# Counting edges per chunk and source block in the first pass, placing them in one round among the products, and loading sum offsets without bounds tests

## The chip, the core and the metric

The kernel runs on one core of a Trainium2 chip: TensorE (PE) with its weight loads (PEld), VectorE (DVE), ScalarE (ACT), GpSimd (POOL), SyncE (SP), which here only issues DMAs, and 16 DMA engines. The metric is the time of one execution in microseconds on the device.

## The reference, cut to what matters

Four graph layers work one after the other on 6250 nodes with 64 features and 200000 edges sorted by `dst`, each followed by an add and a layer norm:

```
x = _layernorm(x + _L0_gnn_ref(x, W, src, dst, etype))      # segment_sum over dst of xw[etype, src]
x = _layernorm(x + _L1_gnn_ref(x, edge_index))              # mean over dst of x[src] + x[dst]
x = _layernorm(x + _L2_gnn_ref(x, edge_index, W1, b1, W2, b2))   # two gcn layers
x = _layernorm(x + _L3_gnn_ref(x, edge_index, edge_weight, edge_attr, ...))
# L3: h = silu([x[row], x[col], attr, d] @ ew1 + eb1); m = silu(h @ ew2 + eb2)
#     agg = segment_sum(m, row = src); upd = silu([x, agg] @ nw1 + nb1) @ nw2 + nb2; x + upd
```

Layers 0 to 2 sum by destination. Layer 3 sums its messages by source, so its edges have to be brought into another order.

## The kernel before, in words

Nodes are padded to NP = 6272 = NT x 128 with NT = 49 tiles ("blocks"). Edges are laid out as 128 partitions x KT = 1568, in NCH = 28 chunks of CH = 56 columns or NCE = 56 chunks of CE = 28. The stages run one after the other, each an `nc.Block()`, at whose end all engines meet.

`edge_lists` makes integer and bf16 lists from the edges (`dst_tile`, the keys) on VectorE while TensorE and ScalarE make the relation table.

`gather_pass(0)` is the first pass. For each of 28 chunks GpSimd issues 56 indirect DMAs (L583) that fetch rows of the relation table. VectorE then sums along the edges with 64 scans (L607). Beside this, from the third chunk on, each chunk makes two of the 52 tiles of the dense matrix `counts` (how many edges lead from source to destination): VectorE writes one-hot rows (`dve_counts`, L808, L812), TensorE multiplies them (L836), ScalarE copies the result to memory (L860). The loop `by_pairs` has two chunks in its body; GpSimd reuses a chunk's buffer when the scans of two chunks earlier are done.

`degrees` turns sums into node degrees and row numbers. `collect(0)` and `node_stage(0)` finish layer 0.

`product(l)` for l = 1, 2, 3 multiplies `counts` by the node features, which are split into three bf16 parts (L1090, L1092). SyncE loads one tile of `counts`, 1.6 MB, into one of four buffers (`tile_in`). TensorE does 49 matmuls per tile into one of four PSUM banks (L1055), and may start a tile when VectorE has reduced the tile four earlier (`product_sb`). VectorE reduces a bank (L1071) and combines it (L1075). `in_fours` unrolls four tiles in the loop body.

Among the tiles VectorE sorts edges by source block for layer 3. `bin_tiles` (L937, L938) makes the block number of each edge. In product 1 `count_bin` runs once per tile: a compare (L942), a scan over all 1568 columns (L944) and a copy (L950). Between products 1 and 2 `dve_bin_bases` (L977 to L1010) makes the start of each block in each of 8 parts of the edges, with two matmuls of `pe_bin_sums` in between. In products 2 and 3 `place_bin` runs every second tile: compare and scan as before, eight scaled adds (L957) and an add (L962).

`edge_tables` prepares tables; `edge_mlp` is the largest stage. For each of 56 chunks VectorE makes put addresses (`addresses`, first line L1540) and 28 rows of sums (`extend`, L1560); then GpSimd scatters the 28 columns to `slots` (L1524). From the fifth chunk on, a block of eight groups of already scattered slots is worked on beside each chunk: SyncE loads them, TensorE runs five steps per group (39 matmul records, L1662 to L1708), ScalarE four activations or copies, and VectorE makes one-hot rows of the source lane (`hot`, L1579) and adds four results per group into `agg` (`add`, L1594). The columns to which an add goes are read from `tile_row` into registers: `bins` (L1585) loads the eight offsets of two groups on VectorE before every second step, and `sources` (L1679) four offsets per group on TensorE. Both calls give `min_val` and `max_val`. VectorE's loop body holds two chunks. When all is scattered, some ten blocks are left, which run without `extend`. `finish` is the node update.

Of the kernel before, what the change touches and what calls it, by code (L numbers as in the profile page):

```python
# [24 lines left out]
P = 128  # L25
# [33 lines left out]
POS_BITS = 18  # L59
EPS = 1e-5  # L60
# [3 lines left out]
assert UPTO[-1] == NCE and all(g * GR * P >= n * CE * P + NT * (P - 1) - P + 1 for n, g in zip(PART_TURNS, PART_GROUPS))  # L64
# [5 lines left out]
def gnn_kernel(nc, x, src, dst, etype, dst_t, attr_rows, rel_w, gcn_w, bias_rows, ew1, we, ew2, hid_b,  # L70
# [5 lines left out]
    with ctx, nc.allow_non_contiguous_dma(reason="columns of the edge lists"):  # L76
# [53 lines left out]
        bin_f = sb("bin_f", [P, NT])  # L130
# [39 lines left out]
        TS = [sb(f"TS{b}", [P, 512], bf16) for b in range(2)]  # L170
        OT = [sb(f"OT{b}", [P, 512], bf16) for b in range(2)]
# [7 lines left out]
        cum = tail[:, KT // 2:KT // 2 + NT * NCE // 2].bitcast(mybir.dt.float16).rearrange("p (b n) -> p b n", n=NCE)  # L179
        AT = KT // 2 + NT * NCE // 2  # L180
        part_end, bin_base = (tail[:, AT + n * NPART * NT:AT + (n + 1) * NPART * NT].rearrange("p (h b) -> p h b", b=NT)
                              for n in range(2))
        tile_at = tail[:, AT + 2 * NPART * NT:AT + 2 * NPART * NT + 3 * NPART]
# [44 lines left out]
        def check_order():  # L228
# [4 lines left out]
            with block:  # L233
# [19 lines left out]
                def _(pool):  # L253
# [11 lines left out]
                    nc.gpsimd.iota(bin_f[:, :], pattern=[[1, NT]], base=0, channel_multiplier=0,  # L265
# [232 lines left out]
        def edge_lists():  # L498
# [3 lines left out]
            with block:  # L502
# [23 lines left out]
                def _(dve):  # L526
# [15 lines left out]
                    ch.link(nc.vector.tensor_scalar(part_i, src_i, 7, None, ALU.logical_shift_right))  # L542
                    ch.link(nc.vector.scalar_tensor_tensor(out=pair[:, :, 0], in0=dst_i, scalar=float(NT), in1=part_i,
# [25 lines left out]
        def gather_pass(l, table, index, flag=None):  # L569
# [3 lines left out]
            with block:  # L573
# [355 lines left out]
        bins_made, counted_bins, bin_sums = (sem(n) for n in ("bins_made", "counted_bins", "bin_sums"))  # L929
        run = xt[:, NP - KT:NP]  # L930

# [3 lines left out]
        def bin_tiles(dve):  # L935

            ch.link(nc.vector.tensor_scalar(run.bitcast(i32), src_i, 7, None, ALU.logical_shift_right))  # L937
            ch.link(nc.vector.tensor_copy(dst_tile, run.bitcast(i32)))  # L938

        def find_bin(b, n):  # L940

            nc.vector.tensor_scalar(hits, dst_tile, bin_f[:, ds(b, 1)], None, ALU.is_equal).then_inc(bins_made, 1)  # L942
            nc.vector.wait_ge(bins_made, n)
            nc.vector.tensor_tensor_scan(run, hits, hits, 0.0, ALU.add, ALU.max).then_inc(bins_made, 1)  # L944
            nc.vector.wait_ge(bins_made, n + 1)
# [7 lines left out]
        def place_bin(b):  # L953

            find_bin(b, b * 4 + (2 * NT + 1))
# [5 lines left out]
            nc.vector.wait_ge(bins_made, b * 4 + (2 * NT + 3))  # L961
            nc.vector.tensor_tensor(slot_f, slot_f, run, ALU.add).then_inc(bins_made, 1)  # L962
            nc.vector.wait_ge(bins_made, b * 4 + (2 * NT + 4))

        def pe_bin_sums(pe):
            n = NPART * NT
            pe.wait_ge(counted_bins, 1)
            nc.tensor.matmul(PS[4][:, 0:n], upto[:, :], run[:, 0:n], start=True, stop=True)
            nc.tensor.matmul(PS[5][:, 0:n], ones[:, :], run[:, 0:n], start=True, stop=True).then_inc(bin_sums, 1)

        def dve_bin_bases(dve):

            n = NPART * NT
            here, tiles_i, tiles, ends = (run[:, a * n:(a + 1) * n] for a in range(4))
            tiles_i = tiles_i.bitcast(i32)
            by_part = [v.rearrange("p (h b) -> p h b", b=NT) for v in (here, tiles, ends)]
            nc.vector.memset(slot_f, 0.0)  # L977
            for h in range(NPART):
                ins = nc.vector.tensor_copy(part_end[:, h, :], cum[:, :, UPTO[h] - 1])
            ch.link(ins)  # L980
            nc.vector.tensor_copy(by_part[0][:, 0, :], part_end[:, 0, :])
            nc.vector.tensor_tensor(by_part[0][:, 1:NPART, :], part_end[:, 1:NPART, :], part_end[:, 0:NPART - 1, :],
                                    ALU.subtract).then_inc(counted_bins, 1)
            dve.wait_ge(bin_sums, 1)
            ch.link(nc.vector.tensor_scalar(tiles_i, PS[5][:, 0:n], float(P - 1), None, ALU.add))
            ch.link(nc.vector.tensor_scalar(tiles_i, tiles_i, 7, None, ALU.logical_shift_right))
            ch.link(nc.vector.tensor_copy(tiles, tiles_i))
            for h in range(NPART):
                ins = nc.vector.tensor_tensor_scan(by_part[2][:, h, :], ones[:, 0:NT], by_part[1][:, h, :],
                                                   float(PART_TILE[h]), ALU.mult, ALU.add)  # L990
            ch.link(ins)
            ch.link(nc.vector.tensor_tensor(tiles, ends, tiles, ALU.subtract))
            base = bin_base.rearrange("p h b -> p (h b)")
# [18 lines left out]
        def product(l, values):  # L1012
# [25 lines left out]
            with block:  # L1038
# [9 lines left out]
                def _(pe):  # L1048
# [14 lines left out]
                    if l == 2:  # L1063
                        pe_bin_sums(pe)
# [878 lines left out]
```

## Time and profile before

| what | value |
|---|---|
| runs | median 6490.91 us of 3 (6487.25 to 6490.94) |
| profiled execution | 6493.01 us, its span 6491.1 us |
| mean granted TensorE clock | 0.789 |
| busy | TensorE 63%, VectorE 63%, ScalarE 36%, GpSimd 51% of the span |

The span is from the first to the last instruction of the profiled execution. Shares are means over stages of different kinds, so each stage is read by itself. "issue" names idle time in which an engine waited for nothing that the profile shows. Records with a q behind the engine (DVEq, PEldq) are those of its sequencer, such as register operations, and do not count as busy.

### The profile page before, as it was taken

Reading aid. Unit: us, or ns where it says so; the run is one execution under the profiler, and the core shown is the slowest. Engines: PE = TensorE matmul, PEld = TensorE weight load, DVE = VectorE, ACT = ScalarE, POOL = GpSimd, SP = SyncE. Lnnn points to the kernel's source line nnn. Section 1 sums busy time; section 2 is a strip of 40 time slices with the busy share of each in tenths; the row PEclk is TensorE's granted clock in tenths of the full one; section 3 lists DMA queues with packets and bytes.
Section 4 is the critical chain, followed back from the end, with each engine's and each line's share of the span. In section 5 each row is a group of like instructions: output and inputs, shape, how many; then the busy total and the mean of one; then the engine's idle time right before and its main releaser. Section 6 shows DMA issues by size and latency. Waiting matters only on the chain. (4 is left out here: it accounts for less than half of the span.)

```text
span 6491.1 us, 138327 instructions
## 1 busy us (share of the span) xinstructions
PE 4093.2 (63%) x33555; PEld 3062.8 (47%) x33556; DVE 4100.7 (63%) x15105; ACT 2305.5 (36%) x4845; POOL 3309.1 (51%) x3285
## 2 busy tenths in 40 slices
PE   6623333343333333848686219888888888889997
PEld 2411111111111113848685117777777777777886
DVE  1657777777777775989796335555555555555444
ACT  2143344444333330000001115455455454455554
POOL 0577777777777772000000576666666666666100
PEclk6556666666666665979797559999999999999998
DMA  6286666666666652848482345555555555555332
GB/s 227 67 301 235 233 220 217 225 219 217 223 228 232 232 186 103 331 156 316 173 313 78 123 148 188 170 184 184 183 184 188 170 180 183 181 177 176 99 87 69
DMA packets 547648, 1234.97 MB, mean 190 GB/s; under 512 B 203028, under 2 KB 243853, under 8 KB 510078
## 3 DMA queue, kind: packets, MB, share of 16 engines
q1 hardware_dynamic: 258268, 621.42, 28.8%
q10 hardware_dynamic: 160290, 406.74, 16.7%
q0 software_dynamic: 128608, 202.58, 10.1%
q14 instruction: 447, 3.66, 0.2%
q8 instruction: 35, 0.57, 0.0%
HBM read 617.24 MB, written 626.78 MB: 192 GB/s over the span
## 5 line engine op out<-in xcount | busy, mean ns | idle before, releaser
L1524 POOL DMA_INDIRECT slots<-wide_buf,key_flat x1568 | 1554.4, 991 | 807.0 <-issue 537.7
L583 POOL DMA_INDIRECT wide_buf<-rel_table,get_rows x1568 | 1632.4, 1041 | 553.5 <-issue 532.3
L836 PE MATMUL PS<-xt 128*128 128x392 bf16 x2496 | 727.5, 413 | 1243.5 <-DVE xt L812 1216.8
L836 PEld LDWEIGHTS PS<-xt 128*128 128x128 bf16 x2496 | 203.4, 109 | 1674.7 <-DVE xt L812 1552.6
L1560 DVE SCALAR_TENSOR_TENSOR wide_buf<-wide_buf,same 128x128 f32<-128x128 f32 x1567 | 544.1, 347 | 542.9 <-issue 538.1
L812 DVE TENSOR_SCALAR xt<-lane,key_rel 128x392 bf16<-128x392 f16 x2496 | 815.0, 327 | 0.0
L1055 PE MATMUL PS<-xt,wide_buf 128*128 128x192 bf16 x7203 | 634.3, 252 | 263.3 <-DVE xt L1090 159.6
L1055 PEld LDWEIGHTS PS<-xt,wide_buf 128*128 128x128 bf16 x7203 | 621.0, 143 | 277.6 <-DVE xt L1090 161.1
L1708 PE MATMUL PS<-xt 128*128 128x128 f32 x4024 | 605.1, 296 | 227.5 <-DVE cross L1594 223.2
L1579 DVE TENSOR_SCALAR xt<-key_flat,xt 128x128 f32<-128x128 bf16 x2012 | 582.7, 290 | 250.2 <-PE PS L1708 249.5
L607 DVE TENSOR_TENSOR_SCAN wide_buf<-PS,wide_buf 128x56 f32<-128x56 f32 x1792 | 402.8, 312 | 443.1 <-DMA wide_buf<-rel_table,get_rows 443.1
L1594 DVE TENSOR_TENSOR cross<-cross,PS 128x128 f32 x2012 | 566.3, 281 | 145.0 <-PE PS L1708 135.0
L860 ACT CAST node<-PS 128x392 bf16<-128x392 f32 x832 | 386.0, 480 | 723.4 <-PE PS L836 715.1
L1708 PEld LDWEIGHTS PS<-xt 128*128 128x128 f32 x4024 | 518.1, 201 | 260.6 <-DVE cross L1594 255.8
L1410 POOL DMA_INDIRECT q_starts<-wide_buf,start_row x49 | 59.7, 1219 | 1100.0 <-ACT wide_buf L1322 1085.4
L808 DVE TENSOR_SCALAR xt<-count_bf,key_flat 128x128 bf16<-128x128 bf16 x2496 | 609.9, 244 | 0.0
L1698 PE MATMUL PS<-ew_s,xt 128*128 128x128 f32 x4024 | 603.7, 295 | 0.0
L1759 ACT ACTIVATE xt<-PS 128x512 f32<-128x512 f32 x503 | 300.3, 597 | 759.4 <-PE PS L1698 759.4
L1698 PEld LDWEIGHTS PS<-ew_s,xt 128*128 128x128 f32 x4024 | 505.5, 197 | 118.8 <-issue 118.8
L846 ACT ACTIVATE xt<-count_bf,node 128x128 bf16<-128x128 bf16 x1568 | 477.7, 389 | 21.6 <-ACT node L860 20.7
L1685 PE MATMUL PS<-OT,node 128*128 128x128 bf16 x6036 | 450.1, 224 | 0.0
L1747 ACT ACTIVATE OT<-PS 128x512 bf16<-128x512 f32 x503 | 300.9, 598 | 414.0 <-PE PS L1669 413.8
(268 smaller groups left out, 5441.0 us busy)
## 6 DMA issues: line engine op xcount, KB each, us to landing
wide_buf<-counts SPq DMA_DIRECT2D x147, 1568.0 KB, 8.4
slots<-zeros ACTq DMA_DIRECT2D x28, 6656.0 KB
xt<-slots SPq DMA_DIRECT2D x503, 364.0 KB
q_starts<-zeros ACTq DMA_DIRECT2D x28, 3584.0 KB
wide_buf<-q_starts SPq DMA_DIRECT2D x56, 1792.0 KB
counts<-node ACTq DMA_DIRECT2D x52, 1568.0 KB
sums<-wide_buf SPq DMA_DIRECT2D x28, 1792.0 KB, 9.9
rel_table<-wide_buf ACTq DMA_DIRECT2D x49, 512.0 KB, 2.6
```

The source lines that it names most:

```text
L583: nc.gpsimd.indirect_dma_start(G[u][:, k, :], None, table, rows(get_rows[:, u, k:k + 1]))\
L808: ins = nc.vector.tensor_scalar(place_hot[b][:, j, :], count_bf[:, :], key_slot[:, q, w, 2 * j + 1:2 * j + 2], None, ALU.is_equal)
L812: ins = nc.vector.tensor_scalar(key_hot[b][:, j, :], lane[:, :], key_rel[:, w, j:j + 1], None, ALU.is_equal)
L836: ins = nc.tensor.matmul(PS[b][:, 0:WC], place_hot[b][:, j, :], key_hot[b][:, j, :], start=j == 0, stop=j == WJ - 1)
L846: ins = nc.scalar.activation(hot[b][:, k * P:(k + 1) * P], count_bf[:, :], ACT.Sign, bias=place_off[:, ds(c * CH + (s * HB + k), 1)])
L1055: ins = nc.tensor.matmul(PS[s][:, 0:PARTS * F], bufs[s].rearrange("p (d s) -> p s d", s=NT)[:, k, :], parts[:, k, :, :].rearrange("p a f - ...
L1524: nc.gpsimd.indirect_dma_start(slots, rows(put_at[:, u, k:k + 1]), RB[u][:, k, :], None)\
L1560: nc.vector.scalar_tensor_tensor(out=RB[v][:, k, 0:H], in0=above, scalar=same[:, ds(c * CE + k, 1)], in1=QD[v][:, k, :], op0=ALU.mult, op1 ...
L1579: ins = nc.vector.tensor_scalar(hot_rows[k % 2][:, tile_cols(j)], next_bf, lane_of[k % 4][:, j:j + 1], None, ALU.is_equal)
L1594: nc.vector.tensor_tensor(agg[:, ds(at, P)], agg[:, ds(at, P)], AP[k % 2][:, tile_cols(j)], ALU.add)\
L1698: ins = nc.tensor.matmul(Z2[k % 2][:, tile_cols(j)], h1[k % 2][:, tile_cols(j)], ew2_s[:, :], start=False, stop=j == GR - 1)
L1708: ins = nc.tensor.matmul(AP[k % 2][:, tile_cols(j)], hot_rows[k % 2][:, tile_cols(j)], msg[k % 2][:, tile_cols(j)], start=True, stop=True)
```

## The change

Counting is taken out of product 1. `edge_lists` now also makes `src_tile`, the source block of each edge, in a place of its own. In the first pass, from the third chunk on, each chunk does two calls of a new `count_bin` on VectorE between `dve_counts` and the wait for the gather: a compare and one reduce over the 28 columns of each of the 56 small chunks (52 bins, of which 49 exist). `degrees` makes from this the counts per part (`dve_part_counts`, eight reduces), two matmuls (`pe_bin_sums`) and two copies out of PSUM (`dve_take_sums`). `dve_bin_bases` moves into product 1, between `own_part` and the first tile. `place_bin` is as before, but runs at every third tile of all three products (17, 16 and 16 bins; the seventeenth after product 1's last tile), and the loops of SyncE, TensorE and VectorE there have twelve tiles in their body instead of four. In `edge_mlp` the two register loads lose their limits and have the runtime test of them left out.

```diff
@@ edge_lists
                     ch.link(nc.vector.tensor_scalar(part_i, src_i, 7, None, ALU.logical_shift_right))
+                    nc.vector.tensor_copy(src_tile, part_i)
@@ gather_pass, vector
                         if l == 0:
                             dve_counts(dve, i, u, c, first)
+                            if not first:
+                                for n in range(2):
+                                    count_bin(dve, i * 4 + (2 * u + n - 4))
@@
-        def count_bin(b):
-
-            find_bin(b, b * 2 + 1)
-            nc.vector.tensor_copy(cum[:, ds(b, 1), :].rearrange("p o n -> p (o n)"),
-                                  run.rearrange("p (n k) -> p n k", k=CE)[:, :, CE - 1])
+        def match_bin(dve, b, n):
+
+            nc.vector.tensor_scalar(hits, src_tile, bin_f[:, ds(b, 1)], None, ALU.is_equal).then_inc(bins_made, 1)
+            dve.wait_ge(bins_made, n)
+
+        def count_bin(dve, b):
+
+            match_bin(dve, b, b * 2 + 1)
+            with nc.allow_low_precision(reason="whole numbers up to CE"):
+                nc.vector.tensor_reduce(in_bin[:, ds(b, 1), :].rearrange("p o n -> p (o n)"),
+                                        hits.rearrange("p (n k) -> p n k", k=CE), AX.X, ALU.add).then_inc(bins_made, 1)
+            dve.wait_ge(bins_made, b * 2 + 2)
...
+        def dve_part_counts(dve):
+
+            here = run_parts[0].rearrange("p (h b) -> p h b", b=NT)
+            for h in range(NPART):
+                ins = nc.vector.tensor_reduce(here[:, h, :], in_bin[:, 0:NT, (UPTO[h - 1] if h else 0):UPTO[h]], AX.X, ALU.add)
+            ins.then_inc(bin_counts, 1)
...
+        def dve_take_sums(dve):
+            dve.wait_ge(bin_sums, 1)
+            nc.vector.tensor_copy(run_parts[1], PS[4][:, 0:NB])
+            nc.vector.tensor_copy(run_parts[2], PS[5][:, 0:NB])
...
-            def in_fours(eng, body):
-                for s in range(4):
+            def in_twelves(eng, body):
+                for s in range(12):
                     body(0, s, s, True)
-                with eng.Fori(1, NT // 4) as i:
-                    for s in range(4):
-                        body(i, s, i * 4 + s, False)
-                body(NT // 4, 0, NT - 1, False)
+                with eng.Fori(1, NT // 12) as i:
+                    for s in range(12):
+                        body(i, s, i * 12 + s, False)
+                body(NT // 12, 0, NT - 1, False)
@@ product, vector
-                        if l == 1:
-                            count_bin(t)
-                        elif s % 2 == 0 and (first or not isinstance(i, int)):
-                            place_bin(i * 2 + (s // 2 + 24 * (l - 2)))
-                        elif l == 3 and isinstance(i, int) and i:
-                            place_bin(NT - 1)
+                        if s % 3 == 2:
+                            place_bin(dve, i * 4 + (s // 3 + FIRST_BIN))
...
                         own_part(dve, l)
-                        in_fours(dve, tile)
+                        if l == 1:
+                            dve_bin_bases(dve)
+                        in_twelves(dve, tile)
+                        if l == 1:
+                            place_bin(dve, PLACE[0] - 1)
...
-                    if l == 1:
-                        bin_tiles(dve)
-                    elif l == 2:
-                        dve_bin_bases(dve)
@@ degrees, tensor: pe_bin_sums(pe) at the end; vector:
+                    dve_part_counts(dve)
                     dve.wait_ge(doubled, 1)
...
                     nc.vector.tensor_scalar(cross[:, :], cross[:, :], last_dst[:, 0:1], goes_out[:, 0:1],
                                             ALU.is_equal, ALU.mult)
+                    dve_take_sums(dve)
@@ edge_mlp, bins (VectorE); sources (TensorE) alike
                         return nc.values_load_multi_w_load_instructions(
-                            tile_row[:, ds((m * BLOCK + k) * GR, n * GR)], engines=[nc.vector.engine], min_val=0,
-                            max_val=NP - P)[1]
+                            tile_row[:, ds((m * BLOCK + k) * GR, n * GR)], engines=[nc.vector.engine],
+                            skip_runtime_bounds_check_because=IN_RANGE)[1]
```

## Rows read from the trace of the kernel before

**Rows 1.** The page: busy tenths in 40 slices of the span.

```profile
PE   6623333343333333848686219888888888889997
DVE  1657777777777775989796335555555555555444
```

**Rows 2.** The page's groups: busy us, mean ns, idle before, releaser.

```profile
L583 POOL DMA_INDIRECT wide_buf<-rel_table,get_rows x1568 | 1632.4, 1041 | 553.5 <-issue 532.3
L607 DVE TENSOR_TENSOR_SCAN wide_buf<-PS,wide_buf 128x56 f32<-128x56 f32 x1792 | 402.8, 312 | 443.1 <-DMA wide_buf<-rel_table,get_rows 443.1
```

**Rows 3.** TensorE's timeline, start of each product: start us, us, idle before.

```profile
2566.74 62.56 PE L1055 MATMUL PS<-xt,wide_buf 128*128 128x192 bf16 x735 [98.00 <-DVE xt L1090]
2891.41 46.20 PE L1055 MATMUL PS<-xt,wide_buf 128*128 128x192 bf16 x539 [28.38 <-DVE xt L1090]
3213.73 47.14 PE L1055 MATMUL PS<-xt,wide_buf 128*128 128x192 bf16 x539 [33.20 <-DVE xt L1090]
```

**Rows 4.** VectorE's timeline in and between the three products.

```profile
2546.70 0.98 DVE L937 TENSOR_SCALAR xt<-src_dt 128x1568 int32<-128x1568 int32 x1 [6.41 <-PEq L884]
...
2828.36 0.21 DVE L950 CAST wide_buf<-xt 128x56 f16<-128x56 f32 x1
...
2857.17 1.36 DVE L977 MEMSET row_idx<- 128x1568 f32 x1 [6.17 <-PEq L884]
...
2871.56 1.38 DVE L1008 TENSOR_REDUCE wide_buf<-wide_buf 128x24 f32<-128x1176 bf16 x1
...
2960.82 0.62 DVE L942 TENSOR_SCALAR wide_buf<-src_dt,bin_f 128x1568 bf16<-128x1568 bf16 x1
...
2969.90 0.36 DVE L1071 TENSOR_REDUCE node<-PS 128x192 f32 x1 [0.25 <-DVE row_idx L962]
...
2971.39 0.62 DVE L942 TENSOR_SCALAR wide_buf<-src_dt,bin_f 128x1568 bf16<-128x1568 bf16 x1
...
3152.79 0.28 DVE L1075 SCALAR_TENSOR_TENSOR node<-node,dinv 128x64 f32<-128x64 f32 x1
...
3484.39 1.79 DVE L962 TENSOR_TENSOR row_idx<-row_idx,xt 128x1568 f32<-128x1568 f32 x1
```

**Rows 5.** VectorE's timeline in the edge MLP.

```profile
3886.13 0.18 DVE L1540 TENSOR_SCALAR key_flat<-row_idx 128x28 int32<-128x28 int32 x1 [12.21 <-DMA slots<-wide_buf,key_flat]
...
5008.27 0.35 DVE L1560 SCALAR_TENSOR_TENSOR wide_buf<-wide_buf,same 128x128 f32<-128x128 f32 x1 [2.46 <-issue]
...
5028.62 0.18 DVE L1540 TENSOR_SCALAR key_flat<-row_idx 128x28 int32 x1 [5.84 <-issue]
...
5923.97 0.18 DVE L1540 TENSOR_SCALAR key_flat<-row_idx 128x28 int32 x1
```

**Rows 6.** GpSimd's timeline in the edge MLP: two chunks, 28 issues each.

```profile
4982.53 0.96 POOL L1524 DMA_INDIRECT slots<-wide_buf,key_flat  x1 [8.59 <-DVE wide_buf L1560]
...
5020.50 0.97 POOL L1524 DMA_INDIRECT slots<-wide_buf,key_flat  x1 [1.85 <-issue]
...
5057.18 1.05 POOL L1524 DMA_INDIRECT slots<-wide_buf,key_flat  x1 [0.30 <-issue]
```

**Rows 7.** Sequencer records: L1585 in two chunks (5028.6 to 5114.5), L1679 overall; ns min/median/max.

```profile
L1585 DVEq FUSED_REGOPS  x72: 57/183/190, 5030.0 to 5102.7; - x72
L1585 DVEq SEQ_ASSERT  x64: 23/23/23, 5031.1 to 5102.9; - x64
...
L1679 PEldq FUSED_REGOPS  x2500: 46/146/157, 3855.6 to 6419.3; - x193
```

**Rows 8.** TensorE's timeline in the edge MLP, after VectorE's loop has turned.

```profile
5035.95 1.43 PE L1708 MATMUL PS<-xt 128*128 128x128 f32 x5 [6.63 <-DVE cross L1594]
```

**Rows 9.** Windows: PE, PEld, DVE, ACT, POOL busy; clock, DMA share, GB/s.

```profile
5038.00:5042.00 4.00, 4.00 (x16) 2.79 (x14) 2.35 (x11) 0.60 (x1) 3.09 (x4) 0.50 0.45 127
...
6040.00:6420.00 380.00, 376.65 (x3438) 315.84 (x3436) 162.58 (x797) 207.54 (x351) 0.00 (x0) 1.00 0.29 83
```

**Rows 10.** A window of product 1, while TensorE ran free.

```profile
2596.00:2604.00 8.00, 8.00 (x100) 8.00 (x99) 7.28 (x10) 0.00 (x0) 0.00 (x0) 1.00 0.98 395
```

More of the change, by code:

```diff
@@ L59 @@
 POS_BITS = 18
+NBINS = 2 * (NCH - 2)
 EPS = 1e-5
@@ L63 @@
 assert NCH % 2 == 0 and NCE % 2 == 0 and NH % 2 == 1
-assert UPTO[-1] == NCE and all(g * GR * P >= n * CE * P + NT * (P - 1) - P + 1 for n, g in zip(PART_TURNS, PART_GROUPS))
+assert NBINS >= NT and UPTO[-1] == NCE and all(g * GR * P >= n * CE * P + NT * (P - 1) - P + 1 for n, g in zip(PART_TURNS, PART_GROUPS))
 assert NGROUPS * GR <= TA and P * TA <= 1 << POS_BITS and TA * W % (NCH * 512) == 0
@@ L169, in gnn_kernel @@
         put_at = key_flat[:, 320:320 + 2 * CE].bitcast(i32).rearrange("p (u k) -> p u k", u=2)
-        TS = [sb(f"TS{b}", [P, 512], bf16) for b in range(2)]
-        OT = [sb(f"OT{b}", [P, 512], bf16) for b in range(2)]
+        bits = sb("bits", [P, 4 * 512], bf16)
+        TS, OT = ([bits[:, (2 * a + b) * 512:(2 * a + b + 1) * 512] for b in range(2)] for a in range(2))
+        src_tile = bits[:, 0:KT]
         key_rel = sb("key_rel", [P, WT, WJ])
@@ L960, in place_bin @@
             ins.then_inc(bins_made, 1)
-            nc.vector.wait_ge(bins_made, b * 4 + (2 * NT + 3))
+            dve.wait_ge(bins_made, done + 3)
             nc.vector.tensor_tensor(slot_f, slot_f, run, ALU.add).then_inc(bins_made, 1)
-            nc.vector.wait_ge(bins_made, b * 4 + (2 * NT + 4))
-        def pe_bin_sums(pe):
[L966 to L969, printed above, removed]
@@ L971, in dve_bin_bases @@
-        def dve_bin_bases(dve):
[L973 to L976, printed above, removed]
+            dve.wait_ge(bins_made, done + 4)
+        def dve_part_counts(dve):
[3 more added lines that the diff above has]
+            ins.then_inc(bin_counts, 1)
@@ new lines, in pe_bin_sums, with link @@
+        def pe_bin_sums(pe):
+            pe.wait_ge(bin_counts, 1)
+            nc.tensor.matmul(PS[4][:, 0:NB], upto[:, :], run_parts[0], start=True, stop=True)
+            nc.tensor.matmul(PS[5][:, 0:NB], ones[:, :], run_parts[0], start=True, stop=True).then_inc(bin_sums, 1)
+        def dve_take_sums(dve):
+            dve.wait_ge(bin_sums, 1)
+            nc.vector.tensor_copy(run_parts[1], PS[4][:, 0:NB])
+            nc.vector.tensor_copy(run_parts[2], PS[5][:, 0:NB])
+        def dve_bin_bases(dve):
+            made = [0]
+            def link(ins):
+                made[0] += 1
+                ins.then_inc(bin_links, 1)
+                dve.wait_ge(bin_links, made[0])
+            here, upto_here, tiles, ends = run_parts
+            tiles_i = ends.bitcast(i32)
+            by_part = [v.rearrange("p (h b) -> p h b", b=NT) for v in run_parts]
+            base = bin_base.rearrange("p h b -> p (h b)")
@@ new lines, in dve_bin_bases @@
+            link(ins)
+            link(nc.vector.tensor_tensor(tiles, ends, tiles, ALU.subtract))
+            link(nc.vector.tensor_scalar(base, tiles, float(P), -1.0, ALU.mult, ALU.add))
+            link(nc.vector.tensor_tensor(base, base, upto_here, ALU.add))
+            link(nc.vector.tensor_tensor(base, base, here, ALU.subtract))
+            link(nc.vector.tensor_copy(part_end[:, 0, :], by_part[0][:, 0, :]))
+            for h in range(1, NPART):
+                link(nc.vector.tensor_tensor(bin_base[:, h, :], bin_base[:, h, :], part_end[:, h - 1, :], ALU.subtract))
+                link(nc.vector.tensor_tensor(part_end[:, h, :], part_end[:, h - 1, :], by_part[0][:, h, :], ALU.add))
@@ L1041, in tile @@
                     def tile(i, s, t, first):
[L1042 removed]
+                        if not first or s >= 4:
                             wait_counts(sp, (product_ps, t + (before_t - 3)))
[L1044 to L1045 removed]
+                        sp.dma_start(bufs[s % 4], counts[ds(t, 1), :, :].rearrange("o p n -> (o p) n"))\
+                            .then_inc(tile_in[s % 4], 16)
+                    unless(sp, lambda: in_twelves(sp, tile))
                 @block.tensor
@@ L1440, in edge_mlp @@
             TP, OTP, AP = PS[4][:, :].bitcast(bf16), PS[5], PS[6:8]
+            IN_RANGE = "tile_row holds P times a block number, clamped to NT - 1 blocks where it is made"
             ALL = NGROUPS // BLOCK
```

95 lines of the change are left out of this document (39 added, 56 removed).

## The prediction, on record before the changed kernel ran

> **What bounds the kernel now.** I read the page's forty slices first. No engine is busy throughout, and each stage has its own limit [rows 1]. Then I took the groups by line, the timelines of each stage, and the records of the sequencers.
>
> The first gather pass (220 to 2437 us) is paced by GpSimd, which issues 1568 indirect DMAs and whose idle time is all "issue"; VectorE waits 443.1 us there for gathers to land, about 17 us in each of 26 chunks [rows 2]. VectorE work of a few us per chunk lies beside GpSimd there.
>
> In each of the three products TensorE could run faster than it does. Its first 735 matmuls, 15 tiles, ran without a gap in 62.56 us [rows 3], cold start included, since the four banks of PSUM were free. Afterwards it is held by VectorE, and the whole product takes 261.8 us (2566.74 to 2828.57) [rows 3, 4], 5.3 us per tile. VectorE sets that: a tile has a reduce and a combine, and in the first product a 0.62 us compare and a 3.42 us scan for counting. In the second product a placed bin takes from 2960.82 to 2969.90, 9.08 us, and the own work of two tiles from there to the next compare at 2971.39, 1.49 us: 10.6 us per two tiles, 5.3 per tile [rows 4].
>
> In the edge MLP VectorE prepares chunks (L1560) that GpSimd scatters, and adds and makes hot rows for TensorE. Chunk starts stand at 3886.13 and 5923.97, with 48 chunks between: 42.45 us each [rows 5]. GpSimd is not the limit: its first issue of a chunk waited 8.59 us for VectorE's last L1560 [rows 6]. VectorE is held by "issue" before every second step, 2.46 us [rows 5]. The sequencer records say what that is: L1585 loads eight offsets, and for each one there is a 183 ns register operation and a 23 ns assert, 64 asserts in two chunks [rows 7]: 8 x 0.206 = 1.65 us of each stop, the rest being the load itself. A longer stop, 5.84 us, comes at every second chunk, where the loop turns [rows 5]; TensorE then waits 6.63 us [rows 8] and stands at a granted clock of 0.50, the lower of its two levels (1.2 GHz), at 5038 to 5042 [rows 9]. Once GpSimd is done (6040 to 6420) TensorE is busy 376.65 of 380 us at granted clock 1.00 with 3438 matmuls [rows 9]; a group has 39, so that is 88 groups, 4.31 us each and 34.5 us for the eight of a chunk.
>
> **The change, part by part.**
>
> *Counting moves to the first pass.* 52 bins, two in each of 26 chunks: a compare (0.62 us [rows 4]) and a reduce of 1568 bf16 elements. The nearest reduce is L1008, 1176 elements in 1.38 us [rows 4], so 1568 take 1.84 us. With two waits that is about 2.6 us per bin and 5.2 us per chunk. The cover is the 17 us in which VectorE waits for the gather [rows 2]; without it the price would be 52 x 2.6 = 135 us. Behind these instructions on VectorE stand only the chunk's 64 scans, which wait for the gather anyway. The compares may slow GpSimd's issue. The bounds are nothing and their own 52 x 0.62 = 32 us; I take +4, near nothing, as GpSimd's issues go on through VectorE's far denser work in this pass. The new copy in the edge lists (0.98 us, as L937's over the same columns [rows 4]) lies under the relation table's products: 0.
>
> *Degrees.* Eight reduces over 2744 elements at L1008's 1.17 ns are 3.2 us, with starts 3.7; 0.8 of it lies beside a matmul. Two copies of 392 columns add 1.0. The new matmuls are hidden by the later column work. Nothing covers the rest: +4 (bounds 2 and 6).
>
> *Products.* VectorE now has one bin for three tiles: 9.08 + 3 x 0.75 = 11.3 us, 3.8 per tile. TensorE needs 3.92 (8 us hold 100 matmuls, 80 ns each, and a tile has 49), and the transfers, 1.606 MB per tile at 395 GB/s and a share of 0.98, need 4.07 [rows 10]. So VectorE goes from the bound to just under it. I take 4.05 per tile after the 15 seen: 62.56 + 34 x 4.05 = 200.3 us. The four banks let TensorE go 16 us ahead, more than one bin's 9.08. After TensorE's end VectorE has a bin and two tiles' work less one tile of overlap: 9.08 + 1.5 - 4.05 = 6.6.
> - First: 200.3 + 6.6 + 9.1 (the seventeenth bin after the last tile) + 1.7 for the bases, which now stand between `own_part` and the first tile (some 15 us, while TensorE has four banks, about 18 us with its slow start) = 217.7 against 261.8: -44.1; `bin_tiles` goes, 2 x 0.98 [rows 4]: -2.0.
> - Second: 206.9 against 261.7 (2891.41 is its first matmul, 3153.07 the end of its last combine [rows 3, 4]): -54.8; the bases in front of it, 2857.17 to 2873.4 [rows 4], go: -16.2.
> - Third: from 3213.73 to 3486.18, 272.4 [rows 3, 4], to 206.9: -65.5.
>
> Sum -182.6 (with 3.92 per tile -196, with 4.3 -157). TensorE's loop body grows from 4 to 12 tiles and turns twice per product: 0 to 5.8 us each time, taking the stop of rows 5 as the worst; I take +6 in all.
>
> *Edge MLP, VectorE.* Four stops of 2.46 us per chunk shrink by 1.65: 6.6 us per chunk of VectorE's chain. What is late next? TensorE needs 34.5 us per chunk [rows 9]. GpSimd needs for two chunks 4982.53 to 5058.23, less the 1.55 us that it waited beyond its usual 0.30: 74.15, so 37.1 each [rows 6]. So GpSimd becomes the bound, and the gain is capped at 42.45 - 37.1 = 5.35 per chunk. I take 37.9, since the 5.84 us stop and TensorE's slow restart will still break in at times: 48 x 4.55 = -218. Bounds: 37.1 gives -257; if the stops' gain of one chunk in two only comes through, 40, -118; nothing, if the asserts were hidden.
>
> *Edge MLP, TensorE.* It loads four offsets per group, each with a register operation of 146 ns for the test [rows 7]; 0.58 us per group go, but TensorE is already busy 99% at the end [rows 9], so they run ahead of it. Bounds 0 and 88 groups x 0.58 = 51; I take -4.
>
> **Sum.** +4 + 4 - 182.6 + 6 - 218 - 4 = -391. From the span 6491.1: 6100. That execution took 6493.0 with what lies around the span, 2.1 above the median 6490.9, so in runs I predict 6100 as well (6102 less 2).
>
> The 5.84 us stop falls only where VectorE's loop of two chunks turns. By the code that turn has 216 operations, most with a register operation or two beside them, so 500 to 600 instructions (an estimate), of which 128 are the tests that go [rows 7]. A shorter turn may stop less; that is the fifth rival. The Trainium skill (Runtime: NRT & Kernel Launch, Instruction fetch mechanics) says that an engine other than TensorE holds 512 instructions, in two blocks of 256, and that a branch to a target outside them waits for a DMA; by that rule the stop might go, while 1176 matmuls and loads would still fit the 2048 that it gives TensorE. The trace agrees in that the long loop stops, with 5.84 us.
>
> **The rivals.**
> 1. Forecast: products at TensorE's and the transfers' pace, the MLP near GpSimd's. 6060 to 6150. Chance 0.58.
> 2. The MLP follows only half: TensorE's clock falls at each gap of 2 to 6 us, as it has after 6.63 us [rows 8, 9], and the chunk settles at 40: 48 x 2.1 = +101, 6200. For it: the present loop alternates in this way. Against: a gap in the new loop is shorter. 0.14.
> 3. The transfers do not hold 395 GB/s over a product; at some 320, 5.0 us a tile, 45 tiles in three products lose 0.95 each: +128, 6230. For it: the share of the DMA engines was 0.98, with nothing in reserve. Against: 395 was held while TensorE ran free. 0.07.
> 4. The bounds tests run ahead of VectorE's queue and cost nothing, or do not go: the MLP stays, 6318. Against: eight times 0.206 fills the stop. 0.05.
> 5. The loop's stop goes with the 128 shorter records: VectorE is never late, GpSimd sets 37.1: 48 x 0.8 = -38, 6062. 0.12.
> 6. Slower than before: VectorE becomes the bound of the first pass. Above 8.5 us per bin (half of the wait of 17) each us costs 52; all gains are eaten at 8.5 + 391 / 52 = 16 us per bin, beyond which it ends above 6491, say at 6510. The 1568-element scan, the slowest such row, takes 3.42. 0.02.
>
> The rest, 0.02, is split over what I haven't thought of. Faster by over 0.2% 0.97, within 0.2% (what a measurement of this kernel can tell, 13 us) 0.01, slower 0.02. The range that keeps 8 in 10 takes in rival 5 with cheaper products below, 6040, and rivals 2 and most of 3 above, 6225.
>
> **What would show it.** L607 still waits for its gather, 11 to 12 us per chunk instead of 17, and GpSimd's issues keep their pace. In the products TensorE waits for `counts` transfers, hardly for L1071, and each ends 205 to 220 us after its first matmul. L1585 has no assert; VectorE's stop before L1560 is 0.8 us; L1540 comes every 37 to 39 us; GpSimd's wait for L1560 at chunk starts shrinks to almost nothing. Wrong would make it: VectorE's own tile work above 1.3 us (then it stays the bound of the products), a loop end that costs TensorE many us under full transfers, or a chunk above 40 us.

## The result and the profile after

The changed kernel takes 7241.6 us (median of 4 runs, 7223.5 to 7252.6) against 6489.1 us (4 runs, 6478.2 to 6490.9) of the kernel before on the same chip: ratio 1.1161, 95% interval 1.1148 to 1.1175. It is 752 us slower, where 391 us faster was forecast. The profiled execution has a span of 7241.4 us at a mean granted clock of 0.789, the same clock as before.

Two things happened, and they have to be read apart. The stages ahead of the edge MLP became faster, as forecast. VectorE's timeline and TensorE's timeline (start us, us, what it did, idle before) have the products:

```profile
2782.92 1.79 DVE L970 TENSOR_TENSOR row_idx<-row_idx,xt 128x1568 f32<-128x1568 f32 x1
...
3039.01 0.28 DVE L1094 SCALAR_TENSOR_TENSOR node<-node,dinv 128x64 f32<-128x64 f32 x1
...
3308.89 0.28 DVE L1094 SCALAR_TENSOR_TENSOR node<-node,dinv 128x64 f32<-128x64 f32 x1
...
3499.18 0.12 DVE L1561 TENSOR_SCALAR key_flat<-row_idx 128x28 int32<-128x28 int32 x1
```

```profile
2568.21 19.09 PE L1076 MATMUL PS<-xt,wide_buf 128*128 128x192 bf16 x196 [95.58 <-DVE xt L1105]
2587.46 182.11 PE L1076 MATMUL PS<-xt,wide_buf 128*128 128x192 bf16 x2205 [0.15 <-DVE node L1090]
2832.41 200.34 PE L1076 MATMUL PS<-xt,wide_buf 128*128 128x192 bf16 x2401 [62.84 <-DVE xt L1105]
3102.50 200.12 PE L1076 MATMUL PS<-xt,wide_buf 128*128 128x192 bf16 x2401 [33.14 <-DVE xt L1105]
```

These answer to [rows 3, 4]. TensorE now runs through the second and the third product without a gap. The products last 216.5, 206.9 and 206.7 us (first matmul to VectorE's last operation), and VectorE starts its first chunk of the edge MLP at 3499.2 instead of 3676.6, 177.4 us earlier. The rows of that first instruction in the kernel before (ns min/median/max, first and last start; the second is its register operation, which stands at 48 of the 56 chunks):

```profile
L1540 DVE TENSOR_SCALAR key_flat<-row_idx x56: 117/180/377, 3676.6 to 5961.7; 128x28 int32 x48, 128x28 int32<-128x28 int32 x8
L1540 DVEq FUSED_REGOPS  x48: 64/78/93, 3926.3 to 5923.9; - x48
```

From there to the end it took 2814.5 us before (6491.1 - 3676.6), and 3742.2 now: 927.7 more. Groups of the page (busy us, mean ns | idle before, what ended it), answering to [rows 2]:

```profile
L586 POOL DMA_INDIRECT wide_buf<-rel_table,get_rows x1568 | 1633.9, 1042 | 553.7 <-issue 532.5
L1706 PE MATMUL PS<-bits,node 128*128 128x128 bf16 x6036 | 948.6, 232 | 507.8 <-issue 490.0
L1600 DVE TENSOR_SCALAR xt<-key_flat,xt 128x128 f32<-128x128 bf16 x2012 | 593.4, 295 | 988.5 <-PE PS L1729 981.9
L1615 DVE TENSOR_TENSOR cross<-cross,PS 128x128 f32 x2012 | 579.3, 288 | 366.1 <-issue 309.7
L613 DVE TENSOR_TENSOR_SCAN wide_buf<-PS,wide_buf 128x56 f32<-128x56 f32 x1792 | 402.6, 309 | 300.8 <-DMA wide_buf<-rel_table,get_rows 300.8
```

and the same groups in the kernel before:

```profile
L1685 PE MATMUL PS<-OT,node 128*128 128x128 bf16 x6036 | 450.1, 224 | 0.0
L1579 DVE TENSOR_SCALAR xt<-key_flat,xt 128x128 f32<-128x128 bf16 x2012 | 582.7, 290 | 250.2 <-PE PS L1708 249.5
```

L1706 (before L1685) are the matmuls of `sources`, L1615 (before L1594) the adds of `add`: the two places that use the loaded values. Both now wait for "issue". And VectorE now stands 981.9 us before its hot rows (L1600) until TensorE's results come, instead of 249.5: TensorE sets the pace of the stage. The records of the sequencers at the loads (L1606, L1700) and at the uses (ns min/median/max) say why:

```profile
L1606 DVEq TENSOR_LOAD <-src_dt x252: 343/600/1097, 3692.2 to 7172.9; - x126
L1606 DVEq FUSED_REGOPS  x232: 57/64/93, 3763.1 to 7083.6; - x116
...
L1615 DVEq FUSED_REGOPS  x4024: 46/122/196, 3692.9 to 7178.1; - x192
L1615 DVEq SEQ_ASSERT  x4024: 23/23/33, 3693.1 to 7178.2; - x192
...
L1700 PEldq TENSOR_LOAD <-src_dt x503: 327/333/531, 3677.0 to 7162.5; - x168
...
L1706 PEldq FUSED_REGOPS  x12072: 37/94/182, 3677.4 to 7167.9; - x198
L1706 PEldq SEQ_ASSERT  x6036: 18/18/18, 3677.6 to 7167.9; - x195
```

and the same places in the kernel before, loads (L1585, L1679) and uses (L1594, L1685):

```profile
L1585 DVEq SEQ_ASSERT  x2012: 23/23/33, 3866.0 to 6427.1; - x183
...
L1594 DVEq FUSED_REGOPS  x2012: 46/53/59, 3868.1 to 6428.5; - x183
...
L1679 PEldq SEQ_ASSERT  x2012: 18/18/18, 3855.8 to 6419.6; - x183
L1679 PEldq TENSOR_LOAD <-src_dt x503: 327/333/553, 3855.2 to 6418.1; - x168
...
L1685 PEldq FUSED_REGOPS  x6036: 42/46/56, 3856.8 to 6421.1; - x195
```

No assert is left at the loads; the 2012 of each engine are gone. In their place stand two for each of VectorE's 2012 adds (`agg` is written and read at the loaded offset) and one for each of TensorE's 6036 matmuls: 10060 tests instead of 4024. Each comes with one more register operation (12072 instead of 6036 at the matmuls), and "test" means the two together from here on. A value whose range is stated is tested once, where it is loaded. The edit dropped `min_val` and `max_val` together with the test, and an address made of a value without a known range is tested wherever it is used.

TensorE's timeline shows one group:

```profile
5021.83 0.23 PE L1706 MATMUL PS<-bits,node 128*128 128x128 bf16 x1 [0.20 <-issue]
5022.25 0.23 PE L1706 MATMUL PS<-bits,node 128*128 128x128 bf16 x1 [0.20 <-issue]
5022.46 0.42 PE L1683 MATMUL PS<-key_flat,xt 128*108 128x128 bf16 x4
...
5025.95 0.64 PE L1706 MATMUL PS<-bits,node 128*128 128x128 bf16 x6
5026.76 0.23 PE L1706 MATMUL PS<-bits,node 128*128 128x128 bf16 x1 [0.17 <-issue]
...
5029.03 0.42 PE L1683 MATMUL PS<-key_flat,xt 128*108 128x128 bf16 x4
```

Six of this group's twelve matmuls at L1706 follow each other in 0.1 us, and the other six come every 0.42 us or so, each after a wait for "issue". The group takes 5029.03 - 5022.46 = 6.57 us. TensorE's loads L1679 and L1700, one for each of 503 groups, give the mean over the stage: (6418.1 - 3855.2) / 502 = 5.11 us a group before, (7162.5 - 3677.0) / 502 = 6.94 now.

### The profile page after: what moved, and what is told of

It reads as the page before. It is cut to its first block and busy times, and to the rows that moved or that the text cites. A ratio compares the mean times of both kernels' runs of the same rounds, so it can differ in the third digit from the quotient of the medians.

```text
span 7241.4 us, 147863 instructions
## 1 busy us (share of the span) xinstructions
PE 4738.4 (65%) x33555; PEld 3295.4 (46%) x33556; DVE 4205.2 (58%) x15075; ACT 2303.8 (32%) x4845; POOL 3296.5 (46%) x3285
## 5 line engine op out<-in xcount | busy, mean ns | idle before, releaser
L1706 PE MATMUL PS<-bits,node 128*128 128x128 bf16 x6036 | 948.6, 232 | 507.8 <-issue 490.0
L1600 DVE TENSOR_SCALAR xt<-key_flat,xt 128x128 f32<-128x128 bf16 x2012 | 593.4, 295 | 988.5 <-PE PS L1729 981.9
L1706 PEld LDWEIGHTS PS<-bits,node 128*128 x6036 | 523.6, 101 | 914.6 <-issue 893.7
L818 DVE TENSOR_SCALAR xt<-lane,key_rel 128x392 bf16<-128x392 f16 x2496 | 830.3, 333 | 0.0
L1615 DVE TENSOR_TENSOR cross<-cross,PS 128x128 f32 x2012 | 579.3, 288 | 366.1 <-issue 309.7
L1076 PE MATMUL PS<-xt,wide_buf 128*128 128x192 bf16 x7203 | 601.7, 248 | 191.7 <-DVE xt L1105 191.6
L1729 PE MATMUL PS<-xt 128*128 128x128 f32 x4024 | 679.9, 322 | 16.8 <-DVE cross L1615 15.9
L1076 PEld LDWEIGHTS PS<-xt,wide_buf 128*128 128x128 bf16 x7203 | 601.0, 142 | 192.4 <-DVE xt L1105 192.1
L1774 ACT ACTIVATE xt<-PS,hid_s 128x512 f32<-128x512 f32 x503 | 345.6, 687 | 1072.2 <-PE PS L1706 1072.2
L1581 DVE SCALAR_TENSOR_TENSOR wide_buf<-wide_buf,same 128x128 f32<-128x128 f32 x1567 | 547.4, 349 | 131.1 <-issue 123.3
L1719 PE MATMUL PS<-ew_s,xt 128*128 128x128 f32 x4024 | 622.4, 301 | 0.0
L1729 PEld LDWEIGHTS PS<-xt 128*128 128x128 f32 x4024 | 596.3, 227 | 21.8 <-DVE cross L1615 19.6
L1719 PEld LDWEIGHTS PS<-ew_s,xt 128*128 128x128 f32 x4024 | 522.2, 203 | 127.8 <-issue 127.8
L613 DVE TENSOR_TENSOR_SCAN wide_buf<-PS,wide_buf 128x56 f32<-128x56 f32 x1792 | 402.6, 309 | 300.8 <-DMA wide_buf<-rel_table,get_rows 300.8
```

The source lines that it names most:

```text
L818: ins = nc.vector.tensor_scalar(key_hot[b][:, j, :], lane[:, :], key_rel[:, w, j:j + 1], None, ALU.is_equal)
L1076: ins = nc.tensor.matmul(PS[s % 4][:, 0:PARTS * F], bufs[s % 4].rearrange("p (d s) -> p s d", s=NT)[:, k, :], parts[:, k, :, :].rearrange( ...
L1581: nc.vector.scalar_tensor_tensor(out=RB[v][:, k, 0:H], in0=above, scalar=same[:, ds(c * CE + k, 1)], in1=QD[v][:, k, :], op0=ALU.mult, op1 ...
L1600: ins = nc.vector.tensor_scalar(hot_rows[k % 2][:, tile_cols(j)], next_bf, lane_of[k % 4][:, j:j + 1], None, ALU.is_equal)
L1615: nc.vector.tensor_tensor(agg[:, ds(at, P)], agg[:, ds(at, P)], AP[k % 2][:, tile_cols(j)], ALU.add)\
L1706: ins = nc.tensor.matmul(ZP[k % 2][:, tile_cols(j)], P3[:, ds(at[j] + a * NP, P)], OT[k % 2][:, tile_cols(j)], start=False, stop=j == GR - ...
```

## The experiments

For each, the time is the median of 4 runs and the ratio is to the kernel before on the same chip. "Chunk" is the distance of VectorE's chunk starts in the gathering half, (last - first) / 47 of the 48 starts with a register operation: before (5923.9 - 3926.3) / 47 = 42.5 us, changed kernel (6375.8 - 3761.7) / 47 = 55.6. The runs stand on several chips, so kernels of different chips are best compared by their ratios.

**Tests back at the loads**

```diff
                             tile_row[...], engines=[nc.vector.engine],     # and engines=[nc.tensor.engine]
-                            skip_runtime_bounds_check_because=IN_RANGE)[1]
+                            min_val=0, max_val=NP - P)[1]
```

> The changed kernel with one thing put back: the two register loads of the edge MLP (VectorE's of the bins, TensorE's of the sources) state their range 0 to NP - P again and test the values at the load. Theory A (the test has moved from the load to every use of the value): the edge MLP is as before, and what is left is the gain of the counting and the products, 3544 - 3367 = about 178 us of start of the MLP: 6310 us (6290 to 6330), 930 under the changed kernel; the assert rows at the adds and at the matmuls are gone. Rival B (the loads are harmless and the new counting or products slow what follows, by code, buffers or the clock): within 50 us of the changed kernel's 7240.

Measured: 6301.3 us (6294.8 to 6309.7), ratio 0.9717 (0.9697 to 0.9736). Chunk 42.1. TensorE's use has one short register operation and no assert again:

```profile
L1706 PEldq FUSED_REGOPS  x6036: 42/46/56, 3677.2 to 6223.3; - x195
```

Theory A's range holds, and rival B falls. The counting and the products are worth 186 us here, and the load edit alone turned that into a loss.

**Only the load edit**, on the kernel before

```diff
-                            ..., min_val=0, max_val=NP - P)[1]
+                            ..., skip_runtime_bounds_check_because=IN_RANGE)[1]
```

> The kernel before with one thing changed: the two register loads of the edge MLP state no range and leave their test out, as in the changed kernel; first pass and products are the old ones. Theory A (the test moves to every use): 6490 plus the whole growth of the MLP stage, (7241 - 3367) - (6491 - 3544) = 927: about 7415 us (7380 to 7450). Rival B (the loads are harmless): 6280 to 6490.

Measured: 7403.9 us (7394.1 to 7410.4), ratio 1.1415 (1.1394 to 1.1437), 917 us over the kernel before. With the rest of the change the same edit costs 940 (7241.6 - 6301.3), so it costs nearly the same with it and without.

**Range stated, test left out**, on the changed kernel

```diff
-                            ..., skip_runtime_bounds_check_because=IN_RANGE)[1]
+                            ..., min_val=0, max_val=NP - P, skip_runtime_bounds_check_because=IN_RANGE)[1]
```

> The changed kernel with the range 0 to NP - P stated at both loads and the test left out there too, so that neither the load nor the use has one. This is what the prediction had taken the change to do. Theory A: asserts nowhere, 6100 us (6040 to 6150) as forecast, VectorE's chunk in the gathering half 37 to 39 us. Rival C (the tests at the loads lie beside other work): 6310 us as with the tests at the load. Rival B: 7240 us.

Measured: 6186.6 us (6183.8 to 6205.3), ratio 0.9534 (0.9517 to 0.9552). No assert stands at either load or use:

```profile
L1606 DVEq FUSED_REGOPS  x232: 57/64/93, 3752.1 to 6084.8; - x116
...
L1615 DVEq FUSED_REGOPS  x2012: 46/53/53, 3688.8 to 6140.9; - x183
...
L1706 PEldq FUSED_REGOPS  x6036: 37/46/51, 3678.5 to 6134.6; - x195
...
L1561 DVEq FUSED_REGOPS  x48: 64/78/99, 3750.8 to 5652.2; - x48
```

Leaving the tests out does pay once the range is stated: 115 us against the tests at the load. The forecast gave this step 222, and the chunk is (5652.2 - 3750.8) / 47 = 40.5 us, not 37.9. The profiled execution was the longest of the four, 6205.3 us against 6183.8 to 6187.5, so a usual chunk may be up to 0.4 us shorter.

The stops themselves did shrink. Groups of the page with the tests at the load, then with range and without tests:

```profile
L1581 DVE SCALAR_TENSOR_TENSOR wide_buf<-wide_buf,same 128x128 f32<-128x128 f32 x1567 | 543.7, 347 | 547.3 <-issue 541.3
L1600 DVE TENSOR_SCALAR xt<-key_flat,xt 128x128 f32<-128x128 bf16 x2012 | 583.0, 290 | 240.0 <-PE PS L1729 239.9
```

```profile
L1600 DVE TENSOR_SCALAR xt<-key_flat,xt 128x128 f32<-128x128 bf16 x2012 | 582.0, 289 | 565.1 <-PE PS L1729 562.3
L1581 DVE SCALAR_TENSOR_TENSOR wide_buf<-wide_buf,same 128x128 f32<-128x128 f32 x1567 | 544.0, 347 | 99.3 <-issue 91.3
```

VectorE's stops before the rows of `extend` (L1581) shrink by 450 us, from 541.3 to 91.3. But its wait for TensorE's results before the hot rows (L1600) grows by 322 us, from 239.9 to 562.3: most of what VectorE gains it waits for TensorE instead.

**The same on the kernel before**

> The kernel before with the range kept and the test left out at both loads. Theory A: before less the forecast's two MLP terms, 6489 - 218 - 4 = 6267 us (6230 to 6330). Rival C (the tests at the loads lie beside other work): 6489 us. Together with the two kernels that have the new counting and products it says whether the two gains add up: the distance to the changed kernel without tests should be the 178 us of the stages ahead of the MLP.

Measured: 6388.9 us (6387.5 to 6396.4), ratio 0.9851 (0.9833 to 0.9870): 98 us less than before, above the expected range; chunk (5834.6 - 3931.1) / 47 = 40.5. Again under half of the 222. From here down to the changed kernel with range and without tests it is 202 us in runs and 182 in the two spans, against 186 with the tests at the load; so the two gains add up.

**The load edit on one engine only**: VectorE's load as in the changed kernel, TensorE's with range and without test

```diff
     # sources, TensorE; VectorE's bins stay as changed
+                            min_val=0, max_val=NP - P,
```

> The changed kernel, its VectorE load kept as it is (no range, so a test at every add), TensorE's load with range and without test. Theory A1 (the growth is TensorE's: twelve tested matmuls a group, some 0.2 us each, on the engine that sets the pace): most of the 1055 us between this kernel's two neighbours is gone; VectorE's two tests per add are 8 x 0.2 = 1.6 us a group beside TensorE's 4.2, so 6400 us (6250 to 6600). Rival A2 (VectorE's adds hold TensorE up): 7000 us or more.

Measured: 6233.8 us (6231.8 to 6236.2), ratio 0.9616 (0.9600 to 0.9632). And the other way round:

> The changed kernel, its TensorE load kept as it is (no range, so a test at every one of the twelve matmuls of a group), VectorE's load with range and without test. Theory A1: a group takes 4.2 + 12 x 0.2 = 6.6 us or a little more, 7150 us (7000 to 7240). Rival A2: under 6600 us.

Measured: 7221.2 us (7214.7 to 7234.0), ratio 1.1138 (1.1115 to 1.1162).

Theory A1 holds: TensorE's 6036 tests account for nearly the whole loss, 1035 of 1055 us (7221.2 and 7241.6, less 6186.6), and VectorE's 4024 alone cost 47. Its size for VectorE was too high, at some 210 us, and 6233.8 lies below its range. The adds do wait for "issue" 284.3 us there, but VectorE's wait for TensorE's results before L1600 shrinks from 562.3 us to 185.2 on the page, so most of the tests' time takes the place of that wait:

```profile
L1615 DVEq SEQ_ASSERT  x4024: 23/23/33, 3690.9 to 6167.9; - x192
...
  issue: 284.3, 1071
```

**What is left of the chunk.** The rest is about 40.5 us instead of 37.9. Waits of VectorE's first instruction of a chunk (L1561) in the kernel with range and without tests, and TensorE behind it:

```profile
4478.69 0.18 DVE L1561 TENSOR_SCALAR key_flat<-row_idx 128x28 int32 x1 [5.52 <-issue]
4519.04 0.18 DVE L1561 TENSOR_SCALAR key_flat<-row_idx 128x28 int32 x1 [4.47 <-DMA slots<-wide_buf,key_flat]
4561.51 0.29 DVE L1561 TENSOR_SCALAR key_flat<-row_idx 128x28 int32 x1 [5.27 <-issue]
```

```profile
4247.50 0.79 PE L1729 MATMUL PS<-xt 128*128 128x128 f32 x2 [6.04 <-DVE cross L1615]
```

At every second chunk the loop turns, and at most turns VectorE stops for more than 5 us; at some of the others it waits until the scatters of two chunks ago have landed. TensorE's granted clock is 0.62 at 4248 to 4258, after its wait of 6.04 us, and 1.00 at 4258 to 4268.

Loop of four chunks per turn instead of two:

```diff
-                    with dve.Fori(LEAD // 2 + 1, NCE // 2 - 1) as i:
-                        for u in range(2):
+                    with dve.Fori(0, len(LOOP) // 2) as q:     # LOOP = range(LEAD // 2 + 1, NCE // 2 - 1)
+                        for r in range(2):
+                            for u in range(2):              # i = q * 2 + LOOP[0] + r
```

> The kernel with range and without tests (6187 us), and VectorE's loop of the edge MLP turned once in four chunks instead of two. Its chunks in the gathering half take 40.5 us, not the 37.9 of the forecast. Theory C (the stop at the loop's turn, 5.3 us and the slow clock behind it, is what is left): twelve turns fewer, each worth 5 to 9 us: 6187 - 60 to 110 = 6100 us (6075 to 6130). Theory D (the cycle through the two chunk buffers binds: GpSimd 36 us for a chunk, some 8 until its last scatter has landed, 33 for VectorE to prepare the next but one, together 78.3 for two chunks, 39.1 each; the stop lies partly in it): 48 x 1.3 = 62 less at the most, and nothing where the wait for the landing takes the stop's place: 6125 to 6187 us. Rival (a stop per instruction count, not per turn): 6187 us and as many stops as before.

Measured: 6191.5 us (6187.1 to 6194.5), ratio 0.9550 (0.9533 to 0.9566): no gain.

```profile
4310.33 0.18 DVE L1561 TENSOR_SCALAR key_flat<-row_idx 128x28 int32 x1 [4.14 <-DMA slots<-wide_buf,key_flat]
4351.23 0.27 DVE L1561 TENSOR_SCALAR key_flat<-row_idx 128x28 int32 x1 [5.75 <-DMA slots<-wide_buf,key_flat]
4393.01 0.19 DVE L1561 TENSOR_SCALAR key_flat<-row_idx 128x28 int32 x1 [6.14 <-issue]
4430.30 0.17 DVE L1561 TENSOR_SCALAR key_flat<-row_idx 128x28 int32 x1
```

Half of the stops are gone, and waits for the landing took their place: before L1561 VectorE stands 65.9 us in 11 "issue" stops instead of 114.7 in 21, and 225.0 us in 30 waits for the landing instead of 160.1 in 17. Theory C falls as the only cause; theory D's lower case (nothing) is what came.

Rows six to a group:

```diff
-                                if c is not None and s < CHAIN:
-                                    extend(i, c, v, s * GR + j)
+                                for k_row in AHEAD[s * GR + j] if c is not None else ():   # 2, 1, 2, 1 rows
+                                    extend(i, c, v, k_row)
     # lanes(m, k): VectorE also waits for its own hot row of four groups earlier (hot_sb)
```

> The kernel with range and without tests (6187 us), and VectorE prepares the rows of a chunk six to a group in the first five of its eight groups instead of four to a group in seven; same work, and one more wait for VectorE itself in each group. Theory D: the cycle through two buffers shrinks to 36 + 8 + 22 = 66 us for two chunks and binds no more; what is left is GpSimd's 37.1 us or TensorE's eight groups with half a stop, 38.2: 48 x 2.3 to 3.4 less, 6025 to 6080 us, and VectorE's waits for the landing are gone. Theory C: no gain, the stop is still there: 6170 to 6200 us.

Measured: 6260.1 us (6241.4 to 6264.2), ratio 0.9657 (0.9641 to 0.9674), slower. VectorE's wait for the landing is gone from 4200 to 5170, as theory D said, but not the time. In the waits of that window GpSimd now waits for ScalarE's casts, the last part of a chunk:

```profile
POOL slots L1545 <- ACT wide_buf L1757: 106.7, 23, 10.2
```

and TensorE's wait for VectorE's adds doubles, from 70.0 to 150.8 us. Theory D's number falls; theory C's, 6170 to 6200, does too.

The next four separate these. First both edits together, with six rows to a group:

> Both edits on the kernel with range and without tests (6187 us): rows six to a group and VectorE's loop turned once in four chunks. The turn alone gave nothing, since VectorE's wait for the landing of the scatters took the stop's place; the early rows alone took that wait away and cost 70 us. If the two limits stand behind each other (theory C and D together), with both gone the chunk falls under 40 us: 6187 - 48 x 1 to 2 = 6090 to 6140 us. If it is VectorE's denser groups that cost (theory V: fourteen operations of 0.28 us in a group beside TensorE's 4.2, with one more wait for itself), it stays slow: 6190 to 6250 us.

Measured: 6144.5 us (6143.6 to 6147.9), ratio 0.9460 (0.9444 to 0.9476), chunk (5591.8 - 3745.7) / 47 = 39.3. Theory V falls for this kernel; the time ends 4.5 us above the range of theories C and D together. Then the loop of four chunks with five rows to a group:

> As the last, with five rows to a group in six groups, which shortens the cycle through the two buffers by 4.2 us in two chunks, to 74 us, and leaves VectorE's groups less dense. Theories C and D together: 6090 to 6150 us, under the six-row kernel by theory V's measure.

Measured: 6134.2 us (6121.8 to 6138.7), ratio 0.9447 (0.9431 to 0.9463), the fastest kernel here. Its chunk is (5567.0 - 3750.1) / 47 = 38.7 us:

```profile
L1561 DVEq FUSED_REGOPS  x48: 64/64/99, 3750.1 to 5567.0; - x48
```

Five rows to a group, with the loop of two chunks:

> Five rows to a group alone, with the loop turned every two chunks as before. Theory V: between the kernel with four rows (6187 us) and that with six (6260 us), some 6225 us. Theory D: under 6187 us.

Measured: 6217.3 us (6215.8 to 6221.6), ratio 0.9575 (0.9559 to 0.9591), slower than without early rows, as theory V said. Last, four rows to a group and only the added wait:

> The control for the three kernels with early rows: four rows to a group as in the kernel with range and without tests (6187 us), plus the one wait in each group of VectorE for its own last hot row. Theory V with the wait as its cause: 6220 to 6260 us. With the density as its cause: 6187 us within 15.

Measured: 6212.8 us (6193.3 to 6228.2), ratio 0.9564 (0.9538 to 0.9590). The four runs reach from one expected range into the other, so it stays open whether the wait or the denser rows cost the time in the kernels with early rows.

The two limits stand behind each other. Half of the stops removed gives nothing (ratio 0.9550 against 0.9534), early rows alone, with their added wait, cost 0.004 to 0.012 of the ratio, both together gain 0.007 to 0.009. What keeps the chunk at 38.7 us is open. One term stands in no theory here: GpSimd, which otherwise waits 0.30 us between its issues, stands on "issue" for about 7 us once in four chunks in the kernel with range and without tests, and for about 4 us in the fastest kernel. What causes this no run tests:

```profile
4478.87 0.97 POOL L1545 DMA_INDIRECT slots<-wide_buf,key_flat  x1 [7.02 <-issue]
```

## Why the prediction was wrong

**The failed step** is "Edge MLP", both parts. The prediction read `skip_runtime_bounds_check_because` as "the test goes", and counted 8 x 0.206 us per stop of VectorE and 4 asserts per group of TensorE as saved. It took the test as a property of the load. The tests moved to the uses, where TensorE has three matmuls for each value and VectorE two addresses. Against the kernel without tests, TensorE's part costs 1035 us alone (7221.2 - 6186.6) and 1008 beside VectorE's tests (7241.6 - 6233.8), and VectorE's part 47 alone; the forecast, against the tests at the load, had -4 and -218 for the two. TensorE is busy 99% once GpSimd is done [rows 9], and had no wait before these matmuls in the kernel before, so what holds its sequencer longer than its matmuls lengthens the stage. The prediction had used that fact only in one direction, to say that a saving is worth little there. No rival put more work on an engine at the uses; rival 4 ("do not go") came nearest and still ended at 6318.

**The size of the edge MLP's gain** was off too, which the kernels with range and without tests show free of the failure: -222 forecast for the two parts together, -115 measured on the changed kernel and -98 on the kernel before. The stops shrank even more than forecast: from 4200 to 5170 the waits for "issue" before L1581 went from 249.7 us in 92 to 45.1 in 94, 2.7 us each to 0.5, where 2.46 to 0.8 was forecast. The step that failed is what is late next: the prediction took GpSimd, and the runs show VectorE waiting 322 us longer for TensorE, and 55 longer for the scatters' landing (105.0 to 160.1). GpSimd's wait for L1581, forecast to go almost to nothing, went from 217.3 to 119.4. TensorE's 34.5 us per chunk were read where its granted clock was 1.00 [rows 9]; from 4200 to 5170, at 0.93, it is busy 867.88 us for 7488 matmuls, which is 192 groups and 36.2 us for the eight of a chunk, and it stands idle for the rest. GpSimd's 37.1 us was a little high as well: its 56 issues hold a second long wait, 2.23 us at 5023.70, without which they take 36.1 each chunk.

TensorE's own part, -4, was too small: from the last chunk start to the end of the span it took 529.4 us before (6491.1 - 5961.7) and 515.2 with range and without tests (6385.7 - 5870.5). That is 14 us less in a stretch that is nearly all TensorE's; VectorE's tests are gone there too, so the share of each is not shown.

The number is near that of rival 2, which gave a chunk of 40 us and a total of 6200; 40.5 and 6186.6 came. Its cause is at most part of it: the clock does fall after the stop, but when half of the stops are taken away the landing of the scatters holds the next chunk and nothing is gained. The prediction looked at each engine's own work and not at the cycle through two buffers: by the estimate in the expectation of the four-chunk loop, 36 us of GpSimd, 8 for the landing and 33 of VectorE, 39.1 us a chunk.

**Rival 5**, that the stop at the loop's turn goes with 128 shorter records: it stayed, 5.2 to 6.0 us in most turns, without any test. With four chunks in the loop it is 5.6 to 6.1, and comes half as often (11 stops instead of 21). The Trainium skill (Runtime: NRT & Kernel Launch, Instruction fetch mechanics) says that a taken branch to a target outside the two pages held waits for a DMA; the traces agree in that the number of stops follows the number of turns. How large the code of a turn is, no run here measured.

**The stages ahead of the edge MLP** came out near the forecast, with two small terms too high:

| step | forecast | measured |
|---|---|---|
| first pass, 52 bins | +4 | +0.5 (VectorE's first operation of `degrees` at 2437.24 instead of 2436.78) |
| reduce of 1568 elements | 1.84 us | 1.79 us |
| wait for gathers, L613 | 11 to 12 us per chunk | 300.8 / 26 = 11.6 us |
| degrees | +4 | +3.4 (end of VectorE's last operation in `degrees`, 2451.18 instead of 2447.29, less the 0.5) |
| products | 217.7, 206.9, 206.9 | 216.5, 206.9, 206.7 |
| turns of TensorE's loop | +6 | 0, no gap in 2401 matmuls |
| start of the edge MLP | -168.6 | -177.4 |

VectorE places a bin for every three tiles, and TensorE takes 200.2 / 49 = 4.09 us a tile, where 4.05 was forecast. A window from 2815 to 3022 has the DMA engines at a share of 0.94 and 378 GB/s; rival 3's 320 did not come. One sign did not come either: TensorE was to wait for `counts` transfers, and the trace shows no wait between its 2401 matmuls. Whether the transfers or TensorE itself hold the 4.09 is not shown.

## What to carry to other kernels

Leaving out a test is not the same as leaving out the knowledge that made it: state a value's range and skip the test, or, as here, the test comes back at every address made of it; count the asserts of the sequencers (SEQ_ASSERT, and the line they stand at) before and after. Price a register operation on the engine that sets the pace of its stage by the uses of a value, not by its loads. When a wait is removed, look for the cycle through the buffers (fill, send, land), not only for the busiest engine: here two limits of nearly equal length had to be eased together, and each alone gave nothing or a loss. And when a stop of one engine is removed, read what that engine waits for next: here VectorE's stops went and its wait for TensorE grew.

## What the runs showed of the hardware

Where a tested address held TensorE back, its matmuls came every 0.42 us; without tests they ran at 0.07 us each (twelve in 0.83 us at 4235.87, granted clock 1.00). The mean group rose from (6132.8 - 3678.2) / 502 = 4.89 us without tests to 6.94. VectorE carried 4024 such tests at 47 us in all, while its wait for TensorE's results shrank by 377 us (562.3 to 185.2). And a test at the load costs 206 ns of VectorE's sequencer and 146 + 18 = 164 ns of TensorE's. Taking 2012 of them from each of the two, 415 us on VectorE's alone by that price, gave back 98 to 115.
